# Half-height products laid in pairs on both halves of TensorE's rows, in an eight-core attention and expert-mixture kernel

## The chip, the cores and the metric

The kernel runs on the eight cores of one Trainium2 chip. Each core takes four of the 32 batch rows and nothing passes between cores. The metric is the time of one execution on the device, in microseconds (us), of the slowest core. Lower is better.

## What is computed

The reference, cut to what matters, for `x` of 32 rows x 250 positions x 128 channels:

```python
h = conv(sign(x), sign(kernel))              # 3 taps, 250 -> 248 positions, 64 channels
h = (h + bias - mean) * rsqrt(var + 1e-3) + beta
a = layernorm(layernorm(h)) * g + b          # two norms in a row
q, k, v = split(a @ qkv_w + qkv_b)           # 64 channels each
p = softmax(q @ k.T + rel_bias) * scale      # rel_bias[i, j] = table[j - i + const]
h = h + layernorm((p @ v) @ proj_w + proj_b) * g2 + b2
t = layernorm(h)
s, idx = top_k(t @ Wg.T + bg, 2)             # 8 experts, the best two by position
c = softmax(s), scattered to the 8 experts
h = h + sum_e c[e] * (relu(t @ W1[e].T + b1[e]) @ W2[e].T + b2[e])   # 256 hidden units
```

All of it is float32 apart from the signs.

## The kernel before

The kernel is written engine by engine: each engine has a list of calls in a fixed order, and semaphores are the only thing that joins them. Nothing reorders the lists. The order in each list, and the table `BANKS` that gives every product a place in one of the eight PSUM banks, were written out by hand beforehand. A call `free(name, warm=n)` on PE waits until the bank's last product has been drained and then issues `n` idle matmuls of 256 bf16 columns (`keep_busy`), which compute nothing.

A batch row b has 248 positions in two tiles j of 124 (`T`, `NJ`). The stages, for each row:

- **Front.** SP and ACT load parameters and x; DVE makes signs, PE convolves (`conv`), DVE scales and shifts (`conv_out`, `shift`), takes a layer norm whose power of -0.5 is raised on POOL (`power`), and writes `z`. A chain of small products folds norm weights, key, query, value and projection weights into two matrices, `kkW` and `vW`.
- **Attention.** `z_T` transposes z, `keys` and `values` multiply it, `scores` gives 124 x 248 for each tile, `scores_out` on DVE adds the relative bias (`hankel`) and takes a minimum, `exps` on ACT exponentiates, `prob_T` transposes, `attend` multiplies with v. ACT copies each product out of PSUM. Contractions here run over 65 rows of the array: 64 channels and a row of ones.
- **Norms.** On DVE: `stats`, `moments`, `variance`, `gain`, `add_attention`, then the same again for the second norm, `normalise_ffn`. PE then transposes (`x_T`).
- **Experts.** The four rows go in three steps s: row 0, rows 1 and 2 together, row 3 (248, 496 and 248 columns). The first layer `w1(n)` has 16 products for a step, n = 0 to 47. In the trace a float32r product is one record and a float32 product two, each with a weight load. For float32r ACT and POOL first split the weights into a high and a low part (`w1_high`, `w1_low`), DVE splits x into the two halves of the array's rows (`x_high`, `x_low`), and each product is two matmuls (L420, L421). Each result goes through relu on ACT or DVE. The second layer `w2(i)` and `w2_last(b)` (L433) does four float32 matmuls, two and two on both halves of the array's output columns. `weigh` on DVE multiplies with the gates, POOL adds (`add_products`, `add_last`), `out_all`, `out_first` and `out_last` transpose back, `finish` adds the residual and SP and ACT store.
- **Gates.** `gate(s)` on PE, then the chain `gate_first`, `gate_sum`, `gate_largest`, ... `combine(s)` on DVE with one exponential on ACT, then `comb_T(s)` on PE, a copy and a DMA to DRAM on ACT (`comb_T_out`), and four DMAs on SP that broadcast the gates to all partitions (`combine_broadcast`, tile `cbc`). `weigh` waits for those.

Names used below: `bank` are PSUM banks, `hid` hidden units, `prod` weighed products, `xhl` the split x, `smin` the minimum of a tile of scores.

Of the kernel before, what the change touches and what calls it, by code (L numbers as in the profile page):

```python
# [30 lines left out]
FULL_RATE = 256  # L31
NW = [max(n, FULL_RATE) for n in N]
# [3 lines left out]
W1_CHUNKS = 8  # L36
W1_COLS = E * HID // W1_CHUNKS
# [11 lines left out]
    "inv conv1 conv3 v0 s1 pT0 kk2 s4 pT4 w1_4 xT1 w1_10 xT2 w1_29 w1_20 gate2 w1_23 y5 w1_31".split(),  # L49
    "conv0 conv2 zT0 kk0 s0 zT2 v2 s5 v3 s7 pT6 xT0 w1_3 w1_6 w1_5 w1_2 y0 w1_30 w1_34 w1_33 w1_44 out2".split(),  # L50
    "qkvT kkW zT1 v1 kk1 s2 pT3 kk3 s6 pT7 at3 w1_19 w1_38 w1_18 y4 out0 last2 out1".split(),
    "zT3 pT1 at0 at1 at2 w1_1 w1_12 w1_11 w1_15 gate1 w1_37 w1_21 w1_32 w1_17 cT2 w1_42 w1_24 y9".split(),
    "s3 pT2 pT5 w1_9 gate0 xT3 w1_41 cT0 w1_28 cT1 y2 w1_25 y6 w1_45 last1 out3".split(),
    "w1_0 w1_14 w1_35 w1_27 w1_36 w1_43 y10 y8 w1_46 last3".split(),
    "w1_13 w1_7 y1 w1_40 w1_47".split(),
    "w1_8 w1_16 w1_22 w1_39 w1_26 last0".split(),
# [19 lines left out]
def audio_tower(nc, x, by_part, by_chan, by_row_in, table_rev, w1T, w2T, out):  # L76
    ctx = ExitStack()
    with ctx:
# [3 lines left out]
        def sem(name):  # L82
# [17 lines left out]
        ln2g = rowp[0:T, R_G:R_B]  # L100
# [5 lines left out]
        id_r = sb("id_r", [128, 128], F32R)  # L106
# [10 lines left out]
        lnW = sb("lnW", [CA, CA])  # L117
        qkvT = sb("qkvT", [C, 3, CA])
        kkW = sb("kkW", [CA, CA])
        vW = sb("vW", [CA, C])  # L120
        w1_raw = sb("w1_raw", [128, E * HID])
        w1_hi = sb("w1_hi", [128, E * HID], F32R)
        w1_lo = sb("w1_lo", [128, E * HID], F32R)
        w2_sb = sb("w2_sb", [128, E, 2, C])
        wg_sb = sb("wg_sb", [128, 2 * E], F32R)
# [13 lines left out]
        zT = sb("zT", [CA, NB, SEQ])  # L139
        kk = [sb(f"kk{b}", [CA, SEQ]) for b in range(NB)]  # L140
        v = [sb(f"v{b}", [T, NJ, C]) for b in range(NB)]
# [5 lines left out]
        y2 = [sb(f"y2_{b}", [T, NJ, C]) for b in range(NB)]  # L147
        xn = y2
        xhl = [sb(f"xhl{b}", [T, NJ, 2 * C], F32R) for b in range(NB)]
# [4 lines left out]
        xT = [sb(f"xT{s}", [128, NW[s]], F32R) for s in range(STEPS)]  # L154
        o_sb = [sb(f"o{b}", [T, NJ, C]) for b in range(NB)]
        g0, gt, oh1, oh2, c1, c2, m8 = (
            [sb(f"{nm}_{s}", [T, NT[s], E]) for s in range(STEPS)] for nm in ("g0", "gt", "oh1", "oh2", "c1", "c2", "m8"))
# [24 lines left out]
        s_zones = sem("z_ones_row_ready")  # L182
# [4 lines left out]
        s_h = sem("h_ready")  # L187
        s_kq = sem("kernel_signs_ready")
        s_lnw = sem("ln_matrix_chain")
        s_kkw = sem("key_matrix_ready")  # L190
        s_vw = sem("value_matrix_ready")
        s_w1h = sem("w1_high_ready")
        s_w1l = sem("w1_low_ready")
        s_wg = sem("gate_weights_chain")
        s_sign = sem("sign_ready")
# [9 lines left out]
        s_h2 = sem("h2_ready")  # L205
        s_hi = sem("xn_high_ready")
        s_lo = sem("xn_low_ready")
        s_g0 = sem("gate_half_ready")
# [51 lines left out]
        def _(sp):  # L260
            def combine_broadcast(s):
# [26 lines left out]
        def _(pe):  # L288
# [678 lines left out]
```

## Time and profile before

| | |
|---|---|
| runs of the kernel before | 75.78, 76.8, 78.69 us; median 76.8 |
| the profiled execution | 75.81 us |
| its span on core 5, the slowest | 73.6 us; the others 70.6 to 73.4 |
| busy on core 5 | PE 67.0, PE weight load 49.8, DVE 47.3, ACT 33.1, POOL 24.1 us |
| idle matmuls | 107 of 478 PE instructions, 21.1 us busy |

The span goes from the first to the last instruction; 2.2 us of the profiled execution lie around it. PE's busy time counts the idle matmuls too, so its 91% says little by itself. A matmul's record lasts longer than the time until the next one may start, so costs are read from the spacing of records: the chain of work in order of time shows it.

### The profile page before, as it was taken

Reading aid. Unit: us, or ns where it says so; the run is one execution under the profiler, and the core shown is the slowest. Engines: PE = TensorE matmul, PEld = TensorE weight load, DVE = VectorE, ACT = ScalarE, POOL = GpSimd, SP = SyncE. Lnnn points to the kernel's source line nnn. Section 1 sums busy time; section 2 is a strip of 40 time slices with the busy share of each in tenths; the row PEclk is TensorE's granted clock in tenths of the full one; section 3 lists DMA queues with packets and bytes.
Section 4 is the critical chain, followed back from the end, with each engine's and each line's share of the span. In section 5 each row is a group of like instructions: output and inputs, shape, how many; then the busy total and the mean of one; then the engine's idle time right before and its main releaser. Section 6 shows DMA issues by size and latency. Waiting matters only on the chain.

```text
span 73.6 us, 1594 instructions; the slowest of 8 cores (70.6 to 73.6 us)
## 1 busy us (share of the span) xinstructions
PE 67.0 (91%) x478; PEld 49.8 (68%) x478; DVE 47.3 (64%) x237; ACT 33.1 (45%) x92; POOL 24.1 (33%) x40
## 2 busy tenths in 40 slices
PE   5999999999999999899999999999999904999950
PEld 4777679778897986999668982458357202885640
DVE  4184399963449989799998999369502068452450
ACT  3401121559769795299937965326408100320000
POOL 2030039770339793617030000003700005951600
PEclk9999999999999999999999999999999999659999
DMA  0899999600000000000000000451399940001013
GB/s 1 223 203 150 249 243 220 151 22 0 0 0 0 4 9 0 0 0 0 0 0 4 0 13 0 80 180 29 80 227 205 234 81 0 9 0 35 0 35 69
DMA packets 4509, 5.08 MB, mean 69 GB/s; under 512 B 1625, under 2 KB 4118, under 8 KB 4502
## 3 DMA queue, kind: packets, MB, share of 16 engines
q1 hardware_dynamic: 3806, 4.42, 26.3%
q10 hardware_dynamic: 696, 0.57, 4.0%
q8 instruction: 4, 0.07, 0.4%
q14 instruction: 3, 0.02, 0.1%
HBM read 4.70 MB, written 0.29 MB: 68 GB/s over the span
## 4 chain that ended last, share of the span: by engine, by line
PE 73%; DMA 11%; DVE 6%; SPq 4%; issue 2%; ACT 0%; DVEq 0%
PE bank L294 18%; PE bank L433 12%; PE bank L420 9%; PE bank L421 8%; DMA cbc<-c_dram 8%; PE bank L361 5%; SPq L268 4%; PE bank L379 3%; DMA c_dram<-cT 3%; DVE prod L877 2%; PE bank L459 2%; PE bank L346 2%; PE bank L353 2%; PE bank L331 2%; PE bank L368 2%
## 5 line engine op out<-in xcount | busy, mean ns | idle before, releaser
L566 ACT ACTIVATE hid<-bank,part 128x248 f32<-128x248 f32 (+1 forms) x32 | 15.1, 535 | 15.3 <-PE bank L421 15.1
L294 PE MATMUL bank<-const-bfloat16-1.0 128*128 128x256 bf16 x107 | 21.1, 303 | 0.8 <-PEq L960 0.8
L433 PE MATMUL bank<-hid,w_sb 128*64 128x248 f32 (+1 forms) x104 | 16.1, 441 | 2.8 <-DVE prod L877 2.8
L420 PE MATMUL bank<-xT,w_hi 128*128 128x256 f32 (+1 forms) x48 | 15.8, 349 | 0.0
L421 PE MATMUL bank<-xT,w_lo 128*128 128x256 f32 (+1 forms) x48 | 14.7, 327 | 0.0
L294 PEld LDWEIGHTS bank<-const-bfloat16-1.0 128*128 128x128 bf16 x107 | 11.1, 112 | 4.1 <-issue 1.1
L433 PEld LDWEIGHTS bank<-hid,w_sb 128*64 128x64 f32 x104 | 6.8, 142 | 9.4 <-DVE prod L877 3.7
L868 DVE TENSOR_SCALAR hid<-bank,part 128x248 f32<-128x248 f32 (+1 forms) x16 | 9.0, 568 | 6.2 <-PE bank L421 6.0
L593 POOL TENSOR_TENSOR rstd<-vin,half 124x2 f32<-124x2 f32 x12 | 8.3, 707 | 13.1 <-DVE vin L736 9.4
L420 PEld LDWEIGHTS bank<-xT,w_hi 128*128 128x128 f32 x48 | 9.4, 195 | 2.8 <-issue 2.3
L421 PEld LDWEIGHTS bank<-xT,w_lo 128*128 128x128 f32 x48 | 9.5, 198 | 0.5
L622 POOL TENSOR_TENSOR acc<-prod 128x248 f32<-128x248 f32 (+1 forms) x3 | 2.7, 890 | 21.4 <-DVE prod L877 21.4
L877 DVE SCALAR_TENSOR_TENSOR prod<-bank,part,cbc 128x248 f32<-128x248 f32 (+1 forms) x9 | 4.6, 554 | 4.2 <-DMA cbc<-c_dram 3.7
L608 POOL TENSOR_TENSOR w_lo<-w_raw,w_hi 128x256 fp32r<-128x256 f32 x8 | 5.7, 725 | 4.5 <-ACT w_hi L527 4.5
L361 PE MATMUL bank<-kk,zT 65*124 65x248 f32 x16 | 4.5, 371 | 0.0
L762 DVE CUSTOM_DVE_ANT_0 s_sb<-bank,hankel 124x248 f32<-124x248 f32 x8 | 3.3, 415 | 1.6 <-PE bank L361 1.3
L541 ACT ACTIVATE prob<-s_sb,smin 124x248 f32<-124x248 f32 x8 | 4.0, 499 | 0.6 <-DVE smin L762 0.6
L379 PE MATMUL bank<-v,pT 124*124 124x64 f32 x32 | 3.9, 265 | 0.0
L379 PEld LDWEIGHTS bank<-v,pT 124*124 124x124 f32 x32 | 3.8, 188 | 0.0
L885 DVE SCALAR_TENSOR_TENSOR prod<-bank,part,cbc 128x248 f32<-128x248 f32 x4 | 1.9, 476 | 2.9 <-PE bank L433 2.7
L509 ACT ACTIVATE pT<-bank 124x248 f32<-124x248 f32 x8 | 2.8, 375 | 1.9 <-PE bank L368 1.8
L629 POOL TENSOR_TENSOR total<-acc,prod 128x248 f32<-128x248 f32 x3 | 2.1, 717 | 2.5 <-DVE prod L885 2.3
(99 smaller groups left out, 93.1 us busy)
## 6 DMA issues: line engine op xcount, KB each, us to landing
w_raw<-in_w1T SPq DMA_DIRECT2D x4, 256.0 KB, 8.1
cbc<-c_dram SPq DMA_DIRECT2D x8, 124.0 KB, 4.6
cbc<-c_dram SPq DMA_DIRECT2D x4, 248.0 KB, 5.0
w_sb<-in_w2T SPq DMA_DIRECT2D x1, 512.0 KB, 9.0
x_in<-in_x SPq DMA_DIRECT2D x4, 125.0 KB, 5.6
out<-o SPq DMA_DIRECT2D x4, 56.0 KB
part<-in_by_part ACTq DMA_DIRECT2D x1, 206.0 KB, 3.1
hankel<-in_table_rev ACTq DMA_DIRECT2D x1, 162.8 KB, 4.6
```

What stands on the lines that cost most here:

```text
L294: nc.tensor.matmul(ps[:, 0:256], idle[:, 0:128], idle, start=True, stop=True)
L361: fills(nc.tensor.matmul(ps[0:T, 0:SEQ], zT[:, b, j * T:(j + 1) * T], kk[b][:], start=True, stop=True), f"s{i}")
L379: last = nc.tensor.matmul(ps[0:T, j * C:(j + 1) * C], pT[b][:, k, j * T:(j + 1) * T], v[b][:, k, :], start=(k == 0), stop=(k == NJ - 1))
L420: nc.tensor.matmul(ps[:, 0:NW[s]], w1_hi[:, col:col + 128], xT[s][:], start=True, stop=False)
L421: fills(nc.tensor.matmul(ps[:, 0:NW[s]], w1_lo[:, col:col + 128], xT[s][:], start=False, stop=True), f"w1_{n}")
L433: last = nc.tensor.matmul(ps[C * e2:C * e2 + C, 0:cols.stop - cols.start], w2_sb[:, 2 * pair + e2, k, :], hid[2 * (SLOTS * s + slot) + e2] ...
L541: nc.scalar.activation(prob[i][:], s_sb[i][:], ACT.Exp, bias=smin[i][:], scale=-1.0, accum_out=rsum[i // NJ][:, i % NJ:i % NJ + 1]).then_i ...
L566: drains(nc.scalar.activation(hid[n][:], product(f"w1_{n}")[:, 0:N[s]], ACT.Relu, bias=b1_sb[:, 2 * expert + k:2 * expert + k + 1]), f"w1_ ...
L593: nc.gpsimd.tensor_tensor(rstd[i][b][:], vin[i][b][:], half[:, 0:NJ], ALU.pow).then_inc(s_pow[i], 1)
L608: nc.gpsimd.tensor_tensor(w1_lo[:, cols], w1_raw[:, cols], w1_hi[:, cols].bitcast(F32), ALU.subtract).then_inc(s_w1l, 1)
L868: drains(nc.vector.tensor_scalar(hid[n][:], product(f"w1_{n}")[:, 0:N[s]], b1_sb[:, 2 * expert + k:2 * expert + k + 1], 0.0, ALU.add, ALU. ...
L877: drains(nc.vector.scalar_tensor_tensor(prod[i][:], product(f"y{i}")[:, 0:N[s]], b2_sb[:, pair:pair + 1], cbc[s][:, pair, :], ALU.add, ALU ...
```

## The change

- **Pairs on both halves of the array's rows.** z is transposed as one 124 x 128 block, so tile 0 of a row lies on partitions 0 to 63 and tile 1 on 64 to 127. Weights are held on both halves. The keys, values and scores of the two tiles, the gate's two tiles and the two experts of a first-layer pair are each a matmul on rows 0 to 63 and one on rows 64 to 127, into two different banks. The row of ones is gone: 1 is added to z's transpose as it is copied out, and the weights are made to fit that.
- **First layer and gate in float32.** The split into high and low parts is gone, with `w1_high` on ACT, `w1_low` on POOL, `x_high`, `x_low` and `gate_weights` on DVE. `w1(m)` is now one pair, m = 0 to 23, for n = 2m and 2m + 1. The weights' DMAs write each expert to one half only.
- **Projection centred once.** The mean over channels is taken out of the projection weights and bias (`centre_projection`, `centre_bias`), and the values are 128 wide: plain, and multiplied by the second norm's gain. So `gain` falls away, and `attend` has 128 columns where it had 64.
- **Norms.** `normalise` becomes a subtraction (`centre_in`, `centre_ffn`) and a multiplication, each one instruction for both tiles.
- **Loads.** ACT's queue now issues only `part`. SP's issues chan, x0, x1, row parameters, x2, x3, the two of hankel, first-layer and second-layer weights.
- **POOL** takes the signs of row 2 and the shift of row 3.
- **Idle matmuls.** 24 at the start and 38 later, where there were 24 and 83.
- **Order** of all lists and the bank table are new.

```diff
@@ tensor engine @@
             def z_T(b, warm=0):
...
-                for j in range(NJ):
-                    last = nc.tensor.transpose(ps[0:C, j * T:(j + 1) * T], z[b][:, j, :], id_sb[0:T, 0:T])
-                fills(last, f"zT{b}")
+                fills(nc.tensor.transpose(ps[:, 0:T], z[b][:].rearrange("p j c -> p (j c)"), id_sb[0:T, 0:T]), f"zT{b}")
+
+            def keys_values(b, warm=0):
+                banks = [free(f"kv{b}_{j}", warm if j == 0 else 0) for j in range(NJ)]
...
+                for j in range(NJ):
+                    nc.tensor.matmul(banks[j][:, 0:T], kkW[half_rows(j), :], zT[b][half_rows(j), :], start=True, stop=True)
+                for j in range(NJ):
+                    fills(nc.tensor.matmul(banks[j][0:T, 128:256], zT[b][half_rows(j), :],
+                                           vW[half_rows(j), :, :].rearrange("p i c -> p (i c)"),
+                                           start=True, stop=True), f"kv{b}_{j}")
+
+            def scores(b, warm=0):
...
+                for j in range(NJ):
+                    fills(nc.tensor.matmul(banks[j][0:T, 0:SEQ], zT[b][half_rows(j), :], kk[b][half_rows(j), :],
+                                           start=True, stop=True), f"s{NJ * b + j}")
...
-            def w1(n):
...
-                nc.tensor.matmul(ps[:, 0:NW[s]], w1_hi[:, col:col + 128], xT[s][:], start=True, stop=False)
-                fills(nc.tensor.matmul(ps[:, 0:NW[s]], w1_lo[:, col:col + 128], xT[s][:], start=False, stop=True),
+            def w1(m, warm=0):
...
+                for e2 in range(2):
+                    fills(nc.tensor.matmul(banks[e2][:, 0:N[s]], w1_sb[half_rows(e2), slot, :], xT[s][half_rows(e2), :],
+                                           start=True, stop=True), f"w1_{2 * m + e2}")
@@ vector engine @@
-            def gain(b):
...
-                    last = nc.vector.scalar_tensor_tensor(y2[b][:, j, :], product(f"at{b}")[0:T, j * C:(j + 1) * C], mean,
-                                                          ln2g, ALU.subtract, ALU.mult)
...
             def normalise_ffn(b):
-                normalise(LN_FFN, b, xn[b]).then_inc(s_xn, 1)
+                dve.wait_ge(s_ctr[LN_FFN], b + 1)
+                dve.wait_ge(s_pow[LN_FFN], b + 1)
+                nc.vector.tensor_tensor(xn[b][:], centred[1][b][:].unsqueeze(2).broadcast_to([T, NJ, 2, C]),
+                                        rstd[LN_FFN][b][:].unsqueeze(2).unsqueeze(3).broadcast_to([T, NJ, 2, C]), ALU.mult
+                                        ).then_inc(s_xn, 1)
@@ order, tensor engine (one line of it) @@
-            attend(2, warm=2); prob_T(6, warm=3); prob_T(7, warm=3); x_T(0, warm=3); attend(3, warm=2); w1(1); w1(3)
+            attend(2); x_T(0, warm=2); prob_T(6); w1(4, warm=2); w1(3); prob_T(7); w1(0); gate(0); attend(3); w1(7)
```

What the orders say, at three places. In the rows, `bank<-kk1,zT` is a product of keys and z's transpose, L294 and L301 are the idle matmuls, and the number after x counts repeats. First PE, from the first tile of row 0's probabilities to its attention, before:

```order
L368 MATMUL bank0<-part,prob0 124x124 x2
L294 MATMUL bank2<-const-bfloat16-1.0 128x256
L361 MATMUL bank2<-kk1,zT 124x248
L294 MATMUL bank4<-const-bfloat16-1.0 128x256
L361 MATMUL bank4<-kk1,zT 124x248
L294 MATMUL bank3<-const-bfloat16-1.0 128x256
L368 MATMUL bank3<-part,prob1 124x124 x2
L294 MATMUL bank1<-const-bfloat16-1.0 128x256
L353 MATMUL bank1<-vW,zT 124x64 x2
L294 MATMUL bank0<-const-bfloat16-1.0 128x256
L346 MATMUL bank0<-zT,kkW 65x248
L294 MATMUL bank3<-const-bfloat16-1.0 128x256 x2
```

and the same place in the change:

```order
L389 MATMUL bank5<-part,prob0 124x124 x2
L361 MATMUL bank6<-part,z3 128x124
L389 MATMUL bank1<-part,prob1 124x124 x2
L382 MATMUL bank3<-kk2,zT2 124x248
L382 MATMUL bank2<-kk2,zT2 124x248
L400 MATMUL bank1<-v0,pT0 124x128 x4
L371 MATMUL bank2<-zT3,kkW 128x124
L371 MATMUL bank6<-zT3,kkW 128x124
L373 MATMUL bank2<-vW,zT3 124x128
L373 MATMUL bank6<-vW,zT3 124x128
```

Row 1's scores have moved ahead of row 0's probabilities, row 2's have come in behind them, and no idle matmul is left between. Second, PE where the first layer begins, before:

```order
L368 MATMUL bank2<-part,prob7 124x124 x2
L294 MATMUL bank1<-const-bfloat16-1.0 128x256 x3
L389 MATMUL bank1<-id_r,xhl0 128x124 x2
L294 MATMUL bank2<-const-bfloat16-1.0 128x256 x2
L379 MATMUL bank2<-v3,pT3 124x64 x4
L420 MATMUL bank3<-xT0,w1_hi 128x256
L421 MATMUL bank3<-xT0,w1_lo 128x256
```

and in the change:

```order
L410 MATMUL bank4<-part,xn0 128x124 x2
L389 MATMUL bank2<-part,prob6 124x124 x2
L301 MATMUL bank4<-const-bfloat16-1.0 128x256 x2
L441 MATMUL bank4<-xT0,w1_sb 128x248
L441 MATMUL bank1<-xT0,w1_sb 128x248
L441 MATMUL bank6<-xT0,w1_sb 128x248
L441 MATMUL bank5<-xT0,w1_sb 128x248
L389 MATMUL bank2<-part,prob7 124x124 x2
L441 MATMUL bank0<-xT0,w1_sb 128x248
L441 MATMUL bank7<-xT0,w1_sb 128x248
L422 MATMUL bank3<-part,xT0 124x8
L422 MATMUL bank1<-part,xT0 124x8
```

The first layer of row 0 now begins before the last two transposes of row 3's probabilities and before its attention. Third, DVE around the last gates, before:

```order
L861 TENSOR_TENSOR comb1<-c1_1,c2_1 124x4x8
L861 TENSOR_TENSOR comb2<-c1_2,c2_2 124x2x8
L868 TENSOR_SCALAR hid38<-bank2,part 128x248
L868 TENSOR_SCALAR hid27<-bank5,part 128x496
L877 SCALAR_TENSOR_TENSOR prod1<-bank6,part,cbc0 128x248
L877 SCALAR_TENSOR_TENSOR prod0<-bank1,part,cbc0 128x248
```

and in the change:

```order
L876 TENSOR_TENSOR comb1<-c1_1,c2_1 124x4x8
L883 TENSOR_SCALAR hid31<-bank1,part 128x496
L883 TENSOR_SCALAR hid37<-bank2,part 128x248
L883 TENSOR_SCALAR hid40<-bank1,part 128x248
L828 TENSOR_TENSOR gt_2<-bank1,rowp 124x8
L828 TENSOR_TENSOR gt_2<-bank7,rowp 124x8
L892 SCALAR_TENSOR_TENSOR prod0<-bank4,part,cbc0 128x248
L837 MAX m8_2<-gt_2 124x8 x2
L892 SCALAR_TENSOR_TENSOR prod1<-bank3,part,cbc0 128x248
```

The gates of step 1 are now finished well ahead of those of step 2, and the first `weigh`, which waits for the broadcast of step 0, stands ahead of step 2's gate chain.

## Rows read from the trace of the kernel before

**Rows 1.** View of the cores: span and mean granted TensorE clock.

```profile
...
core 5: 73.6 us, clock 0.976
...
```

**Rows 2.** Busy us (records) by stretch on core 5: PE, PEld, DVE, ACT, POOL; clock; DMA.

```profile
...
12.40:26.90 14.50, 14.50 (x114) 12.10 (x113) 10.19 (x55) 11.08 (x39) 8.74 (x14) 1.00 0.13 30
26.90:31.00 4.10, 3.83 (x36) 3.34 (x34) 3.70 (x21) 2.15 (x7) 2.25 (x5) 1.00 0.02 4
31.00:40.00 9.00, 9.00 (x71) 7.50 (x70) 8.53 (x53) 6.71 (x18) 2.56 (x4) 1.00 0.00 1
40.00:48.00 8.00, 8.00 (x46) 5.18 (x46) 6.57 (x47) 5.05 (x12) 0.00 (x0) 1.00 0.12 23
48.00:59.00 11.00, 11.00 (x68) 6.18 (x66) 4.43 (x9) 4.44 (x10) 2.15 (x3) 1.00 0.69 160
59.00:61.80 2.80, 0.01 (x2) 0.00 (x0) 2.18 (x5) 0.00 (x0) 0.28 (x1) 1.00 0.23 46
61.80:71.00 9.20, 9.17 (x60) 6.72 (x60) 4.33 (x10) 1.15 (x2) 5.03 (x6) 0.81 0.04 9
...
```

**Rows 3.** The chain, attention stage: start, us, what.

```profile
...
12.38 0.21 PE bank L339 x2
...
14.20 0.38 PE bank L353 x4
14.58 0.11 PE bank L294
...
15.19 0.42 PE bank L361 x2
...
20.51 0.82 PE bank L379 x8
...
```

**Rows 4.** Idle matmuls, all: count, ns min/median/max, first and last start.

```profile
...
L294 PE MATMUL bank<-const-bfloat16-1.0 x49: 272/273/284, 12.1 to 30.0; 128*128 128x256 bf16 x49
...
```

**Rows 5.** The chain, expert stage.

```profile
...
31.11 0.17 PE bank L420
...
31.40 0.12 PE bank L420
...
35.55 0.99 PE bank L433 x8
...
37.92 0.42 PE bank L420
38.34 0.23 PE bank L421
...
44.40 1.81 PE bank L433 x8
...
```

**Rows 6.** The chain, last gates and tail.

```profile
...
48.40 2.34 DMA c_dram<-cT
...
53.91 5.69 DMA cbc<-c_dram
...
```

**Rows 7.** Timeline of DVE: start, us, instruction, [idle before <-releaser].

```profile
...
15.79 0.42 DVE L762 CUSTOM_DVE_ANT_0 s_sb<-bank,hankel 124x248 f32<-124x248 f32 x1 [0.59 <-PE bank L361]
...
23.42 1.11 DVE L792 SCALAR_TENSOR_TENSOR h<-y,rstd,hb 124x64 f32<-124x64 f32 x2
...
31.01 0.48 DVE L792 SCALAR_TENSOR_TENSOR h<-y,rstd,hb 124x64 f32<-124x64 f32 x2 [0.38 <-POOL rstd L593]
...
59.62 2.78 DVE L877 SCALAR_TENSOR_TENSOR prod<-bank,part,cbc 128x248 f32<-128x248 f32 x5 [3.66 <-DMA cbc<-c_dram]
...
```

**Rows 8.** Timeline of ACT.

```profile
...
22.55 1.03 ACT L527 ACTIVATE w_hi<-w_raw 128x256 fp32r<-128x256 f32 x3
...
```

**Rows 9.** Timeline of POOL.

```profile
...
23.04 2.09 POOL L608 TENSOR_TENSOR w_lo<-w_raw,w_hi 128x256 fp32r<-128x256 f32 x3
...
```

**Rows 10.** Issues and landings of the gates' broadcasts, tile cbc.

```profile
...
DMA to landing us min/median/max: 3.3/5.0/6.0
```

**Rows 11.** Core 0 by stretch, columns as in rows 2.

```profile
...
56.00:60.00 4.00, 3.12 (x21) 1.33 (x19) 1.51 (x4) 1.39 (x3) 0.00 (x0) 1.00 0.66 147
...
```

More of the change, by code:

```diff
@@ L303, in free, with twice, half_rows @@
                 return psum[bank]
+            def twice(i):
+                return qkvT[:, i, :, :].rearrange("c n k -> c (n k)")
+            def half_rows(j):
+                return slice(C * j, C * j + C)
             def inv_rows(warm=0):
@@ L483, in _ @@
-            prob_T(1, warm=1); values(2, warm=1); keys(2, warm=1); attend(0, warm=2); prob_T(2, warm=1)
-            prob_T(3, warm=1); scores(4, warm=1); scores(5, warm=1); keys(3, warm=1); attend(1, warm=2)
-            values(3, warm=1); prob_T(4, warm=1); prob_T(5, warm=1); scores(6, warm=1); scores(7, warm=1)
-            attend(2, warm=2); prob_T(6, warm=3); prob_T(7, warm=3); x_T(0, warm=3); attend(3, warm=2); w1(1); w1(3)
-            w1(9); w1(4); w1(0); w1(12); w1(6); w1(13); gate(0); w1(8); x_T(1, warm=1); w1(5); w1(11); w1(7); w1(14)
@@ L496, in _ @@
+            x_T(1); w1(1); w1(6); w1(2); x_T(2); w2(0); w1(5); gate(1); w1(9); comb_T(0); w2_last(0); w1(13); w1(10)
+            x_T(3); w1(15); w2(1); comb_T(1); w1(18); w1(20); w2(2); gate(2); w1(11); w1(12); w1(19); w2(5); w1(8)
+            w2(9); comb_T(2); w1(16); w2(4); w1(17); w2(6); w1(21); w1(14); w1(23); w2(10); w2_last(1); w2(8)
+            w1(22); out_all(0); w2_last(2); out_all(1); w2_last(3); out_first(3); out_all(2); out_last(3)
         @block.scalar
         def _(act):
+            one_col = nc.const_aps.tensor(1.0, [128, 1], F32)
@@ L776, in scaled_eps @@
                                                ).then_inc(s_rr, 1)
-            def gain(b):
-                dve.wait_ge(s_ag[LN_ATTN], b + 1)
-                for j in range(NJ):
-                    mean, _ = moment(LN_ATTN, b, j)
-                    last = nc.vector.scalar_tensor_tensor(y2[b][:, j, :], product(f"at{b}")[0:T, j * C:(j + 1) * C], mean,
-                                                          ln2g, ALU.subtract, ALU.mult)
-                drains(last, f"at{b}")
             def add_attention(b):
-                wait_drained(dve, f"at{b}")
                 dve.wait_ge(s_hb, b + 1)
@@ new lines, in _ @@
+            variance(LN_ATTN, 2); add_attention(1); stats(LN_FFN, 1); scaled_eps(3); moments(LN_FFN, 1)
+            add_attention(2); variance(LN_FFN, 1); stats(LN_FFN, 2); centre_ffn(1); relu(1); moments(LN_FFN, 2)
+            normalise_ffn(1); variance(LN_FFN, 2); centre_ffn(2); stats(LN_ATTN, 3); gate_scores(0)
+            moments(LN_ATTN, 3); gate_largest(0); variance(LN_ATTN, 3); gate_indices(0); normalise_ffn(2)
+            gate_one_hot(0); relu(12); add_attention(3); gate_difference(0); stats(LN_FFN, 3); relu(14)
@@ new lines, in _ @@
+            gate_exp_sum(0); moments(LN_FFN, 3); gate_p1(0); variance(LN_FFN, 3); gate_p2(0); centre_ffn(3)
+            gate_parts(0); gate_scores(1); combine(0); gate_largest(1); normalise_ffn(3); gate_difference(1)
+            relu(19); gate_indices(1); gate_one_hot(1); gate_exp_sum(1); gate_p1(1); relu(27); gate_p2(1)
+            gate_parts(1); relu(21); combine(1); relu(31); relu(37); relu(40); gate_scores(2); weigh(0)
+            gate_largest(2); weigh(1); relu(22); weigh_last(0); gate_indices(2); relu(38); gate_difference(2)
@@ L923 @@
+            weigh(2); gate_one_hot(2); gate_exp_sum(2); gate_p1(2); gate_p2(2); gate_parts(2); combine(2); relu(16)
+            weigh(5); relu(33); weigh(4); relu(34); weigh(6); relu(42); relu(28); relu(46); weigh(9); weigh(10)
+            weigh_last(1); weigh(8); relu(45); finish(0); weigh_last(2); finish(1); weigh_last(3); finish(2)
+            finish(3)
 def kernel(x, L0_tok_kernel, L0_tok_bias, L0_tok_beta, L0_tok_moving_mean, L0_tok_moving_var,
```

416 lines of the change are left out of this document (194 added, 222 removed).

## The prediction

> **What bounds the kernel now.** Read the view of the cores first: the slowest, core 5, spans 73.6 us [rows 1], and 2.2 us lie around it in the profiled 75.81. Then the busy times by stretch [rows 2]. From 12.4 to 26.9, the attention stage, PE is busy for all 14.5 us, DVE for 10.2, ACT for 11.1; from 31 to 59, the experts, PE is busy for all 28 us again. Then PE has nothing for 2.8 us, and the 9.2 us behind that run at a granted clock of 0.81. So PE looks like the bound twice. The chain of waits, in order of time, says of what it is made. In attention, between products of 0.2 to 0.8 us, stand idle matmuls at a spacing of 0.11 [rows 3]: 49 of them until the first layer begins [rows 4], 5.4 of the 18.7 us from 12.38 to 31.11 [rows 3, 5]. They fill waits for ACT and DVE, so only part of them is worth anything. With the experts PE is a real bound: back to back, no idle matmul to speak of. At the end the chain leaves PE for the gates' broadcast, which lands at 59.6 [rows 6], and DVE sat 3.66 us for it [rows 7].
>
> **Front, to the first transpose of z.** Before, it begins at 12.38 [rows 3]. x0 is still second in SP's queue. Rows 2 and 3 of x come behind the row parameters but ahead of hankel, which went beside them. DVE loses the gate's weights and gains the centring of projection and bias; POOL's `power(0)` now stands behind the signs of row 2 and two residuals, which wait for x2 and the row parameters. These about cancel. I take 12.0; between 11.5 and 13.5, as POOL's queue goes.
>
> **Attention, to the first layer.** PE's work for a row, from the spacings [rows 3]: transpose 0.21, keys 0.42 (as wide as a tile of scores), values 0.38, two scores 0.84, two transposes of probabilities 0.42, attend 0.82: 3.09 us, 12.4 for four rows, and 5.4 idle. After, if halves run beside each other: transpose 0.1, keys and values 0.42, scores 0.42, 0.42, and attend still 0.82 or a little over, since its eight records at 0.10 each are spaced like 124-column weight loads: 2.2 us, 8.9 for four, and 16 idle matmuls (1.8). That is 10.7 us against 17.8, and PE stops being the bound. ACT loses eight `w1_high` at 0.34 [rows 8] in this stretch and has twice as many, half as wide, copies of keys and values; I take four at some 0.15 to 0.27. That leaves 9 to 11 us. DVE does 13.9 us from 12.4 to 31 [rows 2]; `gain` and the splitting go, 0.8 us for a row. POOL's `w1_low` goes, 0.70 each [rows 9]. While it ran, an `add_attention` of two instructions took 1.11 us [rows 7] where the same one elsewhere took 0.48; two such places give about 1.3 more. So DVE has 10 to 11. All three engines now have about 10 us for the stage, and its length is handoffs: row 0's scores, first drained at 15.79 before [rows 7], wait for DVE's norms of rows 2 and 3 and come at about 14.7; row 0's attention, 20.51 to 21.3 before [rows 3], ends at 18.1, because row 1's keys, row 2's keys and two weight copies no longer stand ahead; row 2's at about 22.3. xT0 is ready at 23.5 if every handoff is prompt. Walks of this kind come out short, so I take **24.2** for the first `w1`, against 31.11: 6.9 us earlier. The bounds are 23.3 and 27.
>
> **Experts.** Before, a first-layer product of 256 columns is two matmuls at 0.12, a pair of experts 0.48; with 496 columns (a high and a low part at 0.23) 0.90 [rows 5]. After, a pair is two float32 products. No trace of before shows row halves side by side. What it shows is output-column halves: the four products of `w2` on 248 columns take 0.99 us [rows 5], where one float32 product of 248 columns alone takes 0.42 [rows 3]; four in a row would be 1.68. With 496 columns 1.81 for four. So pairs cost 0.42 to 0.5 and 0.83 to 0.9 if row halves behave as column halves, and 0.84 and 1.65 if not. I take 0.45 and 0.87, the near row being that of `w2`. So the first layer does not get faster: 16 x 0.45 + 8 x 0.87 = 14.2 us, before 16 x 0.48 + 8 x 0.90 = 14.9.
>
> PE's list from the first `w1`: first layer 14.2; `w2`, ten of 0.99 and three of 1.81, 15.3; attend(3) and two transposes of probabilities, which used to come before, 1.2; three `x_T` 0.6; gates in float32 0.8; `comb_T` 0.3; the transposes back 2.1; idle 0.2. Behind `w2` the first product of the first layer takes 0.42 where the next takes 0.23 [rows 5]: 0.19, nine times, 1.7. Sum 36.4 us.
>
> Waits on top: `comb_T(0)` stands where PE is after about 8 us, at 32; DVE reaches `combine(0)` at about 33.5, since attend(3) ends at 26 and DVE still has row 1's and 2's norms: 1.5 us. Near the end `w2(8)` needs the bank that `weigh(9)` drains, and that needs the broadcast of step 2. `comb_T(2)` comes at about 47.5. From the step 1 gates' write at 48.40 to the last landing at 59.60 there are 11.2 us for two steps' gates [rows 6]; for one step it is the write 2.3, four issues at 0.6, a landing of 3.3 to 6.0 [rows 10], 8 to 11. PE has 8.7 us of other work between. I take 1 us. Before, the same wait cost 2.8 us and then the clock: matmuls of 248 columns behind it were spaced at twice the time, the level of 1.2 GHz; that stall lay 10 us ahead of the end and is the second thing the new order takes away, by finishing step 1's gates far ahead of step 2's.
>
> **The sum.** 24.2 + 36.4 + 2.5 = 63.1 for PE's end, 71.0 before. Then finish and store as before, 2.6: span 65.7. With 2.2 around it **67.9, say 68 us**, against the profiled 75.81, which is the lowest of the three runs; the median of 76.8 is 1 us above it. A measurement of this kernel tells about 2% from no change, so below 75.3 is faster.
>
> **A rule that speaks against it.** The row shows 0.19 us at the return from column halves to the full array [rows 5]. The Trainium skill (TensorEngine Tiling (Array Packing), Key Properties) says that changing the tiling mode, not just the tile, drains the engine. By that rule the change pays at each step between row halves, column halves and the full array, which it does far oftener.
>
> **Rivals.**
> 1. *Each change of the array's division costs like the return from w2.* PE's list after the first `w1` has some 28 more boundaries of row halves with something else; nine are in the sum. 15 more at 0.1 to 0.19 are 1.5 to 3 us, and 1 in attention: 70 to 72. For it: the 0.42 behind `w2` [rows 5]. Against it: behind attend, on the full array, the first product takes 0.17 where the next takes 0.12, only 0.05 more [rows 5]. 12%.
> 2. *The gate chain becomes the bound.* `weigh(0)` waits for step 0's broadcast, and step 2's `gate_largest` to `combine(2)` stand behind it on DVE. If the broadcast lands 2 to 3 us after DVE gets there, `comb_T(2)` slips to 50, the broadcast to 59, and some 7 us of tail follow: 70 to 71. For it: before, DVE was busy for 15.1 of the 17 us to 48 [rows 2]. 15%.
> 3. *Attention stays a chain.* Handoffs of 0.2 us between PE, ACT, DVE and POOL are what sets it, and the first `w1` comes at 27: 71. The same result if the clock falls in a stage with fewer idle matmuls, 2 us. Against the clock: core 0 kept 1.00 with PE busy for 3.12 of 4 us [rows 11]. 13%.
> 4. *Row halves do not run beside each other: slower.* The pairs then cost 16 x 0.39 + 8 x 0.78 = 12.5 us more in the experts, and 3 in keys, values and scores, part of them hidden: 80 to 83. It decides from about 7.5 us of added time, that is if less than half of the overlap is there. It is also the case in which the change does not do what it says. Against it stand the column halves of `w2`, which do overlap. 7%.
> 5. *Quicker than the sum:* the walk's prompt handoffs, a front at 11.5, no wait at the end: 64.5 to 66. 10%.
>
> **How the numbers follow.** The forecast, 66 to 69.5, has 43%. The range takes in most of rival 5 and the first three rivals, 64.8 to 72.5, and leaves out rival 4 and the far ends of the others, some 17% together. Faster by over 2%: 0.89, all but rival 4 and a small rest; within 2% 0.04; slower by over 2% 0.07.
>
> **What would show it.** In the profile of the changed kernel: two records of `w1` within 0.5 us and a whole pair of 496 columns within 0.9 (else rival 4); the first `w1` at 24 to 25; scores of a row within 0.42; `add_attention` at 0.48 throughout; PE without idle time of over 1.5 us from then to the end, at a clock of 1.00; `comb_T(2)` at 46 to 49; the wait for `cbc` under 1.5 us. If w1 starts in time and the end is late, the expert stage's boundaries or DVE's queue are to blame; if it starts late, the walk through attention is.

## The result and the profile after

The changed kernel takes 68.7 us (median of 4 runs, 68.27 to 68.95); the kernel before took 77.65 beside it (4 runs, 75.78 to 78.69). The ratio is 0.900, 95% interval 0.886 to 0.914; here and below a ratio counts fast runs only, 75.78 and 76.8 for the kernel before, and leaves out slow ones, in which cores of a die show a lower clock and the time is some per cent longer. The forecast was 68.0 us, with a range of 64.8 to 72.5. The profiled execution took 68.27.

The cores first, where [rows 1] had 73.6 at a clock of 0.976:

```profile
core 0: 65.5 us, clock 0.998
core 1: 66.2 us, clock 1.000
```

The other six span 65.5 to 66.1. Before, four cores were at 1.000 with spans of 70.6 to 71.1 and three at about 0.97 with 73 and more, so part of the gain is that no core loses its clock any more: cores at full clock went from about 71 to 65.8, the slowest one from 73.6 to 66.2.

Busy us (records) of PE, PEld, DVE, ACT, POOL by stretch on core 1, then clock and DMA, as in [rows 2]: attention, experts to the first `weigh`, experts to the end of PE.

```profile
11.40:25.90 14.50, 14.06 (x127) 10.53 (x125) 10.90 (x65) 10.34 (x44) 5.26 (x10) 1.00 0.10 29
25.90:44.00 18.10, 18.10 (x131) 10.30 (x130) 14.59 (x89) 11.02 (x30) 3.37 (x5) 1.00 0.14 32
44.00:63.65 19.65, 19.64 (x129) 9.60 (x125) 13.19 (x37) 6.01 (x13) 7.49 (x9) 1.00 0.35 85
```

From the first `w1` to the end PE has no gap at all; the 2.8 us without work and the clock of 0.81 behind it [rows 2] are gone. The chain in attention (start, us, what), beside [rows 3]: L301 is the idle matmul, L353 `conv`, L361 `z_T`, L382 `scores`, L389 `prob_T`, L400 `attend`, L410 `x_T`, L441 `w1`.

```profile
10.28 1.07 PE bank L301 x8
11.34 0.31 PE bank L353 x6
...
12.63 0.11 PE bank L361
...
14.66 0.62 PE bank L382 x4
...
18.37 1.07 PE bank L400 x8
...
21.86 0.21 PE bank L389 x2
22.07 0.88 PE bank L400 x8
...
23.56 1.07 PE bank L400 x8
24.63 0.22 PE bank L301 x2
24.85 0.23 PE bank L410 x2
```

`attend` takes 1.07 behind `scores` and `gate`, which use the row halves, and 0.88 behind `prob_T`, which uses the full array. So of the 0.25 above the 0.82 of before, only 0.06 comes with the 128 columns; 0.19 is the return from the row halves.

And in the expert stage, beside [rows 5]; L453 is `w2`, L430 `comb_T`, L422 `gate`:

```profile
25.93 1.04 PE bank L441 x8
26.97 0.36 PE bank L389 x2
27.33 0.62 PE bank L441 x4
27.95 0.12 PE bank L422 x4
28.07 1.07 PE bank L400 x8
...
30.11 1.46 PE bank L441 x12
...
36.00 1.86 PE bank L441 x8
...
38.22 1.03 PE bank L441 x4
...
48.81 0.20 PE bank L430
```

A group of one pair of 248 columns takes 0.62, of two 1.04, of three 1.46: 0.42 for a pair and 0.20 for the group. With 496 columns one takes 1.03 and two 1.86: 0.83 for a pair and again 0.20 for the group. So two products of 64 rows take the time of one (0.42, the float32 product of [rows 3]), and each group pays once. Coming back is paid too: two records of a float32 transpose take 0.36 behind a group and 0.21 behind other work (L389 above).

The gain lies in front of this stage. From the first `w1` to the end of PE's list the changed kernel takes 37.72 us on seven of its cores. The kernel before takes 36.8 to 37.6 on its four cores at full clock, and in that PE waits 1.2 to 2.1 for the broadcast. Core 3 of the kernel before, first and last product:

```profile
31.26 0.17 PE bank L420
...
67.57 0.45 PE bank L469 x4
```

So on cores at full clock the wait that went is used up by the rest of the list, which now has `attend(3)` and more boundaries in it, and their 5 us come from the first `w1`, which stood at 30.8 to 31.3 and now stands at 25.2 to 25.9. On core 5 of the kernel before, with the longest wait and the lost clock, the stage took 39.9; there another 2.2 us are won.

DVE, with the idle time before an instruction and its releaser, beside [rows 7]:

```profile
11.76 0.29 DVE L698 TENSOR_TENSOR h<-bank,bn_rows 124x128 f32<-124x128 f32 x1 [0.57 <-PE bank L353]
...
15.45 0.42 DVE L771 CUSTOM_DVE_ANT_0 s_sb<-bank,hankel 124x248 f32<-124x248 f32 x1
...
21.19 0.48 DVE L819 SCALAR_TENSOR_TENSOR h<-bank,rstd,hb 124x64 f32<-124x64 f32 x2 [0.88 <-POOL rstd L600]
...
49.11 0.73 DVE L892 SCALAR_TENSOR_TENSOR prod<-bank,part,cbc 128x496 f32<-128x496 f32 x1 [0.30 <-DMA cbc<-c_dram]
```

`add_attention` takes 0.48 where 1.11 stood while POOL split weights, and DVE's only wait for a broadcast is 0.30 where 3.66 stood.

### The profile page after: what moved, and what is told of

Read it like the earlier page. It is cut to its first block, busy times and chain, and to the rows that moved or that the text cites. A ratio compares the mean times of both kernels' runs of the same rounds, so it can differ in the third digit from the quotient of the medians.

```text
span 66.1 us, 1494 instructions; the slowest of 8 cores (65.5 to 66.2 us)
## 1 busy us (share of the span) xinstructions
PE 61.8 (93%) x445; PEld 37.6 (57%) x445; DVE 45.1 (68%) x223; ACT 29.9 (45%) x89; POOL 20.2 (31%) x34
## 4 chain that ended last, share of the span: by engine, by line
PE 92%; ACT 2%; issue 1%; DVE 0%
PE bank L441 25%; PE bank L453 23%; PE bank L301 16%; PE bank L400 6%; PE bank L382 4%; PE bank L479 2%; PE bank L371 2%; PE bank L389 2%; PE bank L410 2%; PE bank L353 2%; PE bank L373 1%; PE bank L422 1%; PE bank L430 1%; PE bank L361 1%; PE bank L471 1%
## 5 line engine op out<-in xcount | busy, mean ns | idle before, releaser
L441 PE MATMUL bank<-xT,w_sb 64*128 64x248 f32 (+1 forms) x96 | 17.4, 470 | 0.3 <-issue 0.3
L453 PE MATMUL bank<-hid,w_sb 128*64 128x248 f32 (+1 forms) x104 | 15.8, 431 | 0.0
L301 PE MATMUL bank<-const-bfloat16-1.0 128*128 128x256 bf16 x62 | 11.2, 327 | 1.4 <-PEq L975 0.8
L441 PEld LDWEIGHTS bank<-xT,w_sb 64*128 64x128 f32 x96 | 8.0, 185 | 6.9 <-issue 4.1
L883 DVE TENSOR_SCALAR hid<-bank,part 128x248 f32<-128x248 f32 (+1 forms) x18 | 10.1, 570 | 2.4 <-PE bank L441 2.2
L453 PEld LDWEIGHTS bank<-hid,w_sb 128*64 128x64 f32 x104 | 6.5, 136 | 6.7 <-issue 3.8
L301 PEld LDWEIGHTS bank<-const-bfloat16-1.0 128*128 128x128 bf16 x62 | 6.6, 116 | 4.3 <-issue 0.7
L632 POOL TENSOR_TENSOR acc<-prod 128x248 f32<-128x248 f32 (+1 forms) x3 | 2.7, 886 | 14.7 <-DVE prod L892 14.7
L400 PE MATMUL bank<-v,pT 124*124 124x128 f32 x32 | 4.4, 282 | 0.0
L400 PEld LDWEIGHTS bank<-v,pT 124*124 124x124 f32 x32 | 3.8, 186 | 0.7 <-ACT pT L517 0.3
L632 POOL TENSOR_TENSOR acc<-acc,prod 128x248 f32<-128x248 f32 (+1 forms) x3 | 2.7, 898 | 3.1 <-DVE prod L892 3.0
L619 POOL TENSOR_TENSOR hb<-h,rowp 124x128 f32<-124x128 f32 x4 | 1.9, 486 | 3.9 <-DMA rowp<-in_by_row 3.7
L724 DVE BATCH_NORM_AGGREGATE mv<-bn 124x2 f32<-124x6 f32 x24 | 2.9, 163 | 0.1
L718 DVE BATCH_NORM_STATS2 bn<-h 124x6 f32<-124x64 f32 x16 | 2.8, 216 | 0.0
```

The source lines that it names most:

```text
L301: nc.tensor.matmul(ps[:, 0:256], idle[:, 0:128], idle, start=True, stop=True)
L400: last = nc.tensor.matmul(ps[0:T, 2 * j * C:2 * (j + 1) * C], pT[b][:, k, j * T:(j + 1) * T], v[b][:, k, :], start=(k == 0), stop=(k == NJ ...
L441: fills(nc.tensor.matmul(banks[e2][:, 0:N[s]], w1_sb[half_rows(e2), slot, :], xT[s][half_rows(e2), :], start=True, stop=True), f"w1_{2 * m ...
L453: last = nc.tensor.matmul(ps[C * e2:C * e2 + C, 0:cols.stop - cols.start], w2_sb[:, 2 * pair + e2, k, :], hid[2 * (SLOTS * s + slot) + e2] ...
L632: nc.gpsimd.tensor_tensor(acc[i][:], one[:], other[:], ALU.add).then_inc(s_acc, 1)
L883: drains(nc.vector.tensor_scalar(hid[n][:], product(f"w1_{n}")[:, 0:N[s]], b1_sb[:, 2 * expert + k:2 * expert + k + 1], 0.0, ALU.add, ALU. ...
```

## The experiments

Eleven variants and the changed kernel once more, on two chips. The kernel before had medians of 78.6 to 79.6 there, and the changed kernel 69.45 (69.09 to 71.4) on the one where it was run again. Two times within the profiles are the finer measures: from the first `w1` to the end of PE's list, 37.72 us on nearly every core of the changed kernel in both its profiles, and from `z_T(0)` to the first `w1`, 13.3 on most.

### Does the overlap exist, and what is it worth?

Both experts of a `w1` pair on rows 0 to 63, nothing else altered:

```diff
-  w1_sb[half_rows(e2), slot, :], xT[s][half_rows(e2), :]
+  w1_sb[half_rows(0), slot, :], xT[s][half_rows(0), :]
```

> The changed kernel, but both products of a first-layer pair use rows 0 to 63 (the even expert's weights and x's lower copy for both; so the odd experts' first layer is computed with the wrong weights, at the same cost). Theory A, the halves really overlap and PE is the bound in the expert stage: a pair of 248 columns goes from a spacing of 0.42 us to 0.84, one of 496 from 0.83 to 1.66, 16 and 8 of them, 13.4 us more; time 68.7 + 13.4 = 82. Theory B, the overlap matters little because ACT and DVE drain the products anyway: under 75.

Measured: 82.2 us, spans 78.8 to 80.4, 13.5 us above the changed kernel. From the first `w1` to the end of PE's list all eight cores take 50.9 us, 13.2 more. Its chain, on core 2:

```profile
26.42 1.87 PE bank L441 x8
...
32.26 2.70 PE bank L441 x12
...
40.64 3.52 PE bank L441 x8
```

The pair costs twice as much: 16 x 0.42 + 8 x 0.83 = 13.4. The 0.20 of each group stays (1.87 is 4 x 0.415 + 0.20), so it belongs to products of half the rows, not to two of them running together. This version is slower than the kernel before, with its split into high and low parts: here float32 products pay only in pairs.

The same in keys, values and scores:

```diff
-  kkW[half_rows(j), :], zT[b][half_rows(j), :]       # and vW, kk
+  kkW[half_rows(0), :], zT[b][half_rows(0), :]
```

> The changed kernel, but keys, values and scores of both tiles use rows 0 to 63 (tile 1 is computed as tile 0; the cost of each product stays). PE's work in attention grows by 0.21 for keys, 0.21 for values and 0.42 for scores of a row, 3.4 us for four. Theory A, attention is a chain of handoffs and PE has slack of some 2 us in 13: 1 to 1.7 us slower, since what lies in row 0's chain and row 3's chain counts and the rest doesn't. Theory B, PE is still the bound in attention: 3.4 us slower or more.

Measured: 73.6 us (72.9 to 75.7), seven spans of 68.8 to 69.5, about 3.3 more. The whole addition arrives. In the chain the scores of a row take 1.03 for 0.62, keys 0.64 for 0.42 and values 0.44 for 0.22, 0.85 a row, and 3.4 for four:

```profile
17.77 0.64 PE bank L371 x4
18.41 0.44 PE bank L373 x4
...
19.52 1.03 PE bank L382 x4
```

From `z_T(0)` to the first `w1` it is 16.2 to 16.6 us where 13.3 stood; behind it nothing changes, 37.72. So the claim "PE stops being the bound" in attention was wrong. The chain of the changed kernel says why: of the 13.3 us on core 1 all but 0.64 are PE's, 2.3 of them idle matmuls, which are issued whether PE has waited or not (`same_half_attn` has 2.0 to 2.4 us of them still). PE has next to no slack there in which a longer product could hide.

### What does a change of the array's division cost?

One idle matmul of 16 columns between pairs, at nine places where pairs stood next to each other; it covers 128 rows in one kernel and 64 in the other:

```diff
+  if mark:
+      nc.tensor.matmul(banks[0][:, 0:16], idle[0:128, 0:128], idle[0:128, 0:16], ...)   # or 0:64
   for e2 in range(2):
```

> The changed kernel with one tiny matmul (16 columns, bf16, over all 128 rows, into a bank that is overwritten) between two first-layer pairs at nine places where they follow each other. Theory A, each step between row halves and the full array costs about 0.2 us each way: 9 x (0.1 for itself + 0.2 to 0.4), 2.7 to 4.5 us slower. Theory B, the 0.2 us seen once for each group of pairs is only the fill of the array at a group's start, whatever went before: 9 x 0.1, 0.9 us slower, as much as the same matmul over 64 rows.

> The same nine tiny matmuls, but over rows 0 to 63 only, so that the array stays divided as the pairs divide it. Theory A: 9 x 0.05 to 0.1, 0.5 to 0.9 us slower than the changed kernel, and 2 to 3.5 us faster than the version over 128 rows. Theory B: the same time as the version over 128 rows.

Measured: 71.6 us (71.1 to 72.0), spans 68.5 to 69.9, with 128 rows; 69.8 us with 64 rows (four of five runs 69.6 to 70.0, one 73.3), spans 66.4 to 67.9. The first two pairs with the 128-row separator, core 2:

```profile
26.89 0.62 PE bank L443 x4
27.51 0.12 PE bank L441
27.62 0.62 PE bank L443 x4
```

and with the one of 64 rows, core 7:

```profile
25.92 0.62 PE bank L443 x4
26.54 0.00 PE bank L441
26.54 0.52 PE bank L443 x4
```

Together 1.36 and 1.14, where two adjacent pairs take 1.04. The separator itself is 0.10; leaving the row halves and coming back is 0.22. Nine times 0.32 and 0.10 are 2.9 and 0.9 us; from the first `w1` to the end of PE's list the two kernels take 40.54 and 38.66 us where 37.72 stood, 2.8 and 0.9 more. Rival 1's mechanism is real, and its price is the one that [rows 5] showed behind `w2`. With a float32 transpose or `attend` in between, instead of this small separator, the round trip costs 0.35 to 0.39: 0.20 on the way in and 0.15 to 0.19 on the way back. The Trainium skill's rule (TensorEngine Tiling (Array Packing), Key Properties) that a change of mode drains the engine agrees with this trace, at about 0.2 us.

### The idle matmuls

All idle matmuls but the 24 at the start taken out of the changed kernel; in the kernel before, all from `z_T(0)` on:

```diff
-  conv(2, warm=8); conv(3, warm=3); z_T(0, warm=3) ...
+  conv(2); conv(3); z_T(0) ...
```

> The changed kernel without its 38 later idle matmuls (the 24 at the start stay). Theory A, they hold the clock: without the 22 in the front PE is idle for half of 6 to 12 us, the granted clock falls to its lower level for a stretch and the time rises by 1 to 3 us. Theory B, they are in the way: the 8 ahead of conv(2) stand between kkW at 10.28 and conv(2) at 11.34, on which the first z waits, and the clock stays; 0.5 to 1.2 us faster.

> The kernel before without the 59 idle matmuls from the first transpose of z on. Theory A, the 49 of them that lie in attention took the time: 5.4 us faster, and most of the change's gain is theirs. Theory B, they fill waits for ACT and DVE: 1 to 2.5 us faster, and the rest of the 5.2 us by which the first layer begins earlier is owed to the pairs and the shorter lists of DVE, ACT and POOL.

Measured for the changed kernel: 70.0 us (69.75 to 70.09), 1.3 more than the 68.7 above, which was not measured beside it; against the kernel before beside it the ratio is 0.907 (0.899 to 0.914), and 0.900 (0.886 to 0.914) stood above, so the loss is small and not clear of noise. Spans are 65.2 to 67.2. On core 1 (columns as above):

```profile
6.00:12.00 6.00, 5.31 (x38) 4.21 (x38) 5.14 (x32) 1.40 (x4) 3.87 (x6) 0.68 0.86 204
12.00:20.00 8.00, 7.99 (x63) 5.94 (x63) 5.34 (x32) 6.32 (x27) 2.33 (x5) 0.81 0.08 24
20.00:32.00 12.00, 11.12 (x86) 7.89 (x84) 10.41 (x69) 9.22 (x31) 4.77 (x7) 1.00 0.00 1
```

The clock falls on every core ahead of the attention stage or early in it, to 0.68 to 0.91 from 6 to 12 us and 0.60 to 0.81 from 12 to 20, and is back within it. This core's first `w1` stands at 24.92, a microsecond ahead of the changed kernel's, because its `z_T(0)` comes at 11.16 instead of 12.63. From there to `w1` it takes 13.8 us where 13.3 stood: the idle matmuls are gone, and slower products and waits of 2 us fill their place. Over the eight cores the first `w1` lies at 24.9 to 26.9, where 25.2 to 25.9 stood. The two effects nearly cancel.

For the kernel before, without 56 (the expectation says 59): 86.0 us (79.45 to 90.6), 6.4 more than on the same chip with them (79.6, 77.0 to 81.5). Neither theory foresaw that. No core of its six runs shows a clock above 0.98, while each of the seven runs with the idle matmuls has cores at 1.00, so the lower clock goes with the change. Core 7, span 83.7:

```profile
6.00:12.00 6.00, 3.96 (x38) 2.96 (x38) 2.30 (x16) 0.33 (x1) 0.01 (x1) 0.86 0.90 172
12.00:20.00 8.00, 7.86 (x38) 6.01 (x37) 4.75 (x25) 2.40 (x8) 4.68 (x9) 0.50 0.39 98
20.00:32.00 12.00, 12.00 (x45) 9.84 (x44) 5.21 (x25) 7.63 (x27) 4.67 (x7) 0.50 0.00 1
32.00:44.00 12.00, 11.70 (x53) 11.00 (x53) 7.76 (x52) 5.78 (x17) 5.01 (x8) 0.50 0.00 0
```

Before the clock fell PE had records for 3.96 of 6 us. Then it has them for all but 0.4 of 32 us, and the clock stays at its lower level, 1.2 GHz, for over 30 us. This is the longest such stretch; on cores 4 and 6, with spans of 73.1 and 73.8, the clock is 1.00 to 20 us, 0.82 to 0.89 up to 44, and 1.00 again. "Only part of them is worth anything" was thus too little for the kernel before: the 56 idle matmuls taken out held its clock. What lets the changed kernel's clock return after a few us with none, and not that of core 7 here, no run isolates.

### The gates' chain

In the kernel before, step 2's broadcast takes the gates of step 0, so that `weigh` of step 2 no longer waits for its own; the broadcast of step 1 comes after it:

```diff
-  sp.wait_ge(s_cw[s], 16)        # step 2
+  sp.wait_ge(s_cw[s % 2], 16)
-  combine_broadcast(0); combine_broadcast(1); combine_broadcast(2)
+  combine_broadcast(0); combine_broadcast(2); combine_broadcast(1)
```

> The kernel before, but step 2 uses the gates of step 0 (its own are computed and written and not used), so that its broadcast is issued ahead of step 1's and only step 1's is late. Theory A, the broadcasts of two steps one behind the other made PE stall for 2.8 us and the clock fall for 1.6 us more: the last landing comes 2 us earlier, PE's stall shrinks below 1 us, 3 to 4 us faster. Theory B, the stall hid other lateness (banks, relus): under 1 us faster.

Measured: 75.9 us (74.9 to 77.6) against 79.6 (77.0 to 81.5). The ratio is 0.974 (0.957 to 0.992), about 2 us, which lies between the two theories (the medians of all runs are 3.6 apart). The profile shows less than Theory A too: PE waited 1.2 to 2.8 us for `weigh` on the eight cores of the kernel before, and now none to 2.8, under 1 on four of them. The broadcast of step 1, now the last one in the queue, is still waited for (1.38 us on core 0, DVE's idle time):

```profile
58.14 1.76 DVE L878 SCALAR_TENSOR_TENSOR prod<-bank,part,cbc 128x496 f32<-128x496 f32 x3 [1.38 <-DMA cbc<-c_dram]
```

Behind the stall, from 61 to 68 us, two of eight cores showed a clock of 0.76 before; here one shows 0.55. These few profiles can't divide the gain between stall and clock.

### The order of loads

hankel and the row parameters go back to ACT's queue:

```diff
-  sp.dma_start(rowp[:], ...); sp.dma_start(hankel[lo:hi, :], ...)
+  act.dma_start(hankel[lo:hi, :], ...); act.dma_start(rowp[:], ...)
```

> The changed kernel with hankel and the row parameters issued on ACT's queue as in the kernel before, so they travel beside x. Theory A, the order of loads matters little, since the front waits for POOL and for idle matmuls, not for x: within 0.3 us. Theory B, x of rows 2 and 3 lands 1 us later and the first z with it: 0.5 to 1 us slower.

Measured: 72.7 us (70.35 to 72.98). Both theories expected a microsecond at most; even the best run is 0.9 above the 69.45 of the repeat on the other chip, and no run of the changed kernel stands beside these. In the profile cores 1, 3 and 4 stand within 0.7 us of where they were (66.2 to 66.6), 5 and 7 take 67.2 and 68.5 at full clock, and cores 0, 2 and 6, at clocks of 0.95 to 0.97, 69.6 to 70.7. Core 0 by stretch, and one line of its DVE:

```profile
6.00:12.00 6.00, 4.89 (x41) 3.53 (x40) 1.93 (x8) 1.04 (x3) 1.02 (x2) 1.00 0.79 176
12.00:20.00 8.00, 7.17 (x45) 4.96 (x45) 5.55 (x35) 2.28 (x10) 5.15 (x9) 0.57 0.12 31
10.87 0.23 DVE L787 BATCH_NORM_STATS2 bias<-rowp 128x6 f32<-128x64 f32 x1 [3.08 <-DMA rowp<-in_by_row]
```

It is above all the row parameters that come late, last in ACT's queue; Theory B had x, which holds up core 6. DVE waits for them until 10.87 here, to 10.8 or 10.9 on cores 2 and 7 too, 8.7 to 9.5 on the others, and 7.2 to 8.3 in the changed kernel. With the same list of idle matmuls PE has less work up to 12 us, and on cores 0, 2 and 6 the clock is then lower. Core 7 got its parameters as late, PE was busy for only 4.48 of the 6 us, and its clock stayed at 1.00; it took 68.5. So lateness alone costs 2.8 us on that core (65.7 in the changed kernel), and a lost clock adds to it on others; what decides whether a core loses it stays open. The order of loads is worth under 1 us where the parameters are in time, and 5.2 in the slowest core (70.7, 65.5 in the changed kernel): the metric is that core.

### Towards a better version

The changed kernel again; with fewer idle matmuls at two places; with three visits to row halves merged into their neighbours; with both.

```diff
-  conv(2, warm=8) ... prob_T(5, warm=7)
+  conv(2, warm=2) ... prob_T(5, warm=3)
```

```diff
-  x_T(3); w1(15); w2(1) ... w2(5); w1(8)
-  w2(9); comb_T(2); w1(16); w2(4); w1(17); w2(6); w1(21); w1(14); w1(23)
+  w1(15); x_T(3); w2(1) ... w2(5); w2(9)
+  comb_T(2); w1(8); w1(16); w2(4); w2(6); w1(17); w1(14); w1(21); w1(23)
```

> The changed kernel once more, beside the three below on one chip, so that they have a reference there. 68 to 69 us.

> The changed kernel with 2 idle matmuls ahead of conv(2) where 8 stood, and 3 ahead of prob_T(5) where 7 stood; nothing else changes. The first 8 held PE 1.07 us in the chain, 0.6 us longer than any product was waited for, and the vector engine then waited 0.57 us for conv(2). Theory A: part of the missed 0.6 us of the front was these idle matmuls; PE and DVE both gain 0.5 us and the first product of the first layer comes 0.4 to 0.6 us earlier, 68 us becomes 67.5. Theory B: what stands behind them (signs of row 2 on the POOL engine, the drains on ACT) takes their place as a wait, and nothing is won, 0 to 0.2 us. Theory C: the clock falls for some us and the kernel becomes 1 us slower.

> The changed kernel with three visits less between row halves and something else in the expert stage: the transpose of row 3's x goes behind w1(15), w1(8) goes behind the transpose of the last gates and next to w1(16), and w1(17) goes behind w2(6), next to w1(14) and w1(21); the lists of ACT and DVE are moved to fit. The work is the same to the instruction. Theory A: each visit saved is worth 0.2 us, as the groups of the first layer (0.42 for a pair and 0.20 for the group) and the two kernels with separators say: 0.6 us earlier at PE's end, 68 us becomes 67.4. Theory B: PE's price for a visit is hidden or the moved calls wait for their operands: 0 or slower.

> Both of these edits at once: fewer idle matmuls ahead of conv(2) and prob_T(5), and three visits less. If the two gains are real and independent they add to 1.0 to 1.2 us, about 67 us and 12% less than the kernel before; if either is only moved into a wait, 67.5 to 68.5.

Measured on one chip: 69.45 (69.09 to 71.4); 69.39 (68.57 to 70.94); 71.49 (70.38 to 72.88); 70.79 (70.34 to 71.41).

Fewer idle matmuls: seven spans lie 0.1 to 0.7 us lower core for core (65.1 to 66.8, where 65.4 to 66.9 stood), but core 0 has 68.3 at a clock of 0.969. On cores 3 and 5 the way from the end of `qkvT`, the first product that ACT drains in the front, to the first `w1` went from 16.8 to 16.1 us; on cores 1, 4 and 7 it is 16.5 to 17.1. In the kernel's time nothing is won: a core whose clock fell takes it back, as in two other runs, whose slowest cores have a clock of 0.967. A and C both came true, on different cores.

Merging is slower. From the first `w1` to the end of PE's list it takes 39.4 to 39.6 us on all cores and, with both edits, 39.4 to 39.7, where 37.72 stood: 1.8 us more, though each saved visit is worth 0.2. What PE waited for on core 3, with the total, the times and the longest wait in us:

```profile
PE bank L430 <- DVE comb L876: 0.7, 1, 0.7
PE bank L453 <- DVE hid L883: 0.7, 1, 0.7
PE bank L441 <- ACT hid L574: 0.6, 1, 0.6
```

None of the three is there in the changed kernel. `comb_T(2)` now comes before DVE has the last gates, since `w1(8)` no longer stands ahead of it. `w2(4)` waits for the relu of `w1(8)`, which went nearly right ahead of it. `w1(21)` waits for ACT's relu of `w1(17)`, whose bank it takes over. Between the calls there had been other products, long enough for the drain. The alternation of first and second layer costs 0.2 us each time and is what hides 0.7 us of relu. No version here beats the changed kernel by an amount that these runs can tell.

## Why the prediction was right, and which steps were not

1. **Front, 12.0 for `z_T(0)`.** It came at 11.9 to 12.8 on the eight cores, 12.63 on core 1, the slowest. The step named POOL's queue as what could move it. What sets the cores apart is the loads: on core 1 the channel parameters are there at 3.51, on core 3 at 2.98, and the end of `qkvT` at 9.05 instead of 8.40; from there to `z_T(0)` both take 3.6 us. The signs of row 2 on POOL (1.06 us) and the eight idle matmuls until 11.34, for whose end DVE waits 0.57, stand in that way on both.
2. **Attention, first `w1` at 24.2.** It came at 25.2 to 25.9, 25.93 on core 1, inside 23.3 to 27. On core 1 it missed by 1.7, 0.6 of that in the front and 1.1 in the stage, 13.3 us for 12.2. The term that failed is the change of the array's division, which the sum has at nothing here: seven entries into the row halves at 0.20 and more (scores at 0.62 for 0.42, keys and values at 0.64 for 0.42), and returns of 0.15 to 0.19 before two transposes and two `attend`, some 2.2 us together. Since only 1.1 us were missed in the stage, some of it must have taken the place of waits that the walk had. Scores were drained at 15.45 (14.7 forecast), row 2's attention ended at 24.63 (22.3). DVE's wait of 0.88 for the power of row 0's second norm on POOL stands beside this. The stage fell from 18.7 to 13.3 us, while the idle matmuls ahead of each product went.
3. **PE stops being the bound.** Wrong: the kernel with both tiles on one half paid nearly in full, 3.3 of 3.4 us.
4. **`w1` pairs at 0.45 and 0.87.** They take 0.42 and 0.83: 13.4 us instead of 14.2. That they overlap was read from column halves, and the kernel without overlap confirms it: 13.4 by the pairs, 13.2 in the stage.
5. **Boundaries.** 1.7 were in the sum, for the return from `w2` alone. The 15 groups of L441 exceed their pairs by 2.8 us together, and four transposes between them take 0.36 where 0.21 is the price elsewhere, 0.6: 3.4 in all, and 0.2 more in attend(3). That is rival 1, which the prediction gave 12%: it put the addition at 1.5 to 3 us here and 1 in attention, and 1.9 and some 2.2 were measured. It forecast 70 to 72; the time is 68.7, and would be some 71 with the 2.5 us of waits that the next step has and that did not come.
6. **PE's list, 36.4, and waits, 2.5.** The list took 37.7: -0.8 pairs, +1.7 boundaries of groups and transposes, -0.3 `w2`, +0.1 for attend(3) and its transposes (a return of 0.2 more, one transpose less), +0.3 `comb_T`, +0.5 the transposes back, -0.2 idle matmuls. No wait came. `combine(0)` was in time although the first layer was late: PE itself arrived at `comb_T(0)` only at 34.81, not 32. At the end PE got to `comb_T(2)` at 48.81 instead of 47.5, and the drains of `weigh` were hidden behind PE's list. So PE ended at 63.65 instead of 63.1.
7. **The stall behind the broadcast and the clock of 0.81** went, as said, and rival 2 did not occur: `weigh(0)` at 43.05 did not wait.
8. **Rest.** Span 66.2 for 65.7, 2.1 around it for 2.2.

The total came within 1% since errors of opposite sign met: +1.7 to the first `w1`, -1.2 behind it. That is in part luck: some 4 us of boundaries that the sum lacked met 2.5 us of forecast waits that did not come, pairs 0.8 cheaper and a walk with waits of its own. The errors are not independent, as a late start of PE's list uses up the waits behind it.

## What to carry to other kernels

Two float32 products of 64 rows on both halves of the array cost as much as one, so a contraction over 64 should be laid in pairs, and several pairs in a row, as each stay in the half-height division costs 0.2 us, and up to 0.4 with the product that follows it. Price these boundaries in every stage of a forecast, not in one. Before such groups are joined, look at what the product in between hides: here it was drains of 0.7 us, and joining cost 1.8 us. Adding up busy times and finding slack isn't enough: where nearly the whole chain lies on one engine, a longer product there is paid in full.

## What the runs showed of the hardware

- A group of matmuls on half the rows costs 0.20 us beyond its products, whether two run side by side or not (0.62, 1.04, 1.46 for one to three pairs; 1.87 for two with both products on one half). Behind such a group two records of a float32 transpose take 0.36 instead of 0.21, and `attend` takes 1.07 instead of 0.88.
- Idle matmuls can be worth more than they cost: without 56 of them the kernel before went from 79.6 to 86.0 us, with TensorE at 1.2 GHz for over 30 us on a core where PE was busy nearly all along (all but 0.4 of 32 us).
- When the row parameters come up to 3.7 us later, single cores lose clock (0.57 from 12 to 20 us), though not every late one, and the slowest core sets the time: 5.2 us more in its span (70.7), less than 1 on three cores beside it.
